# Contiguous loads and stores, x's halves first in the queue, block 1's modulation within chunk 0, and two instead of three experts between the last block's halves

## The diff under test

x, the up and the down weights, and the output lie in memory in pieces, each contiguous, so that a transfer reads or writes one contiguous stretch. The two halves of block 0 and then block 1 are first on SyncE's queue; the conditioning is loaded ahead of the modulation's weight on ScalarE's queue. The zeros of the filler matmuls are a constant and no longer a tile that VectorE clears; 12 and 1 of these matmuls are issued and not 10 and 7. VectorE multiplies x's halves before it takes the reciprocal. The small Silu activation that followed the square root is gone. Block 1's modulating matmul stands inside chunk 0, behind the first half's second pass, and VectorE's work on it ahead of chunk 0's product. At the end, the second half follows two experts behind the first, and the first half's first two passes no longer wait for the low half.

```diff
@@ -44,14 +44,14 @@
-LAG = 3
+LAG = 2
...
-WARM_BEFORE = 10
-WARM_BETWEEN = 7
+WARM_BEFORE = 12
+WARM_BETWEEN = 1
@@ -145,7 +145,7 @@
-        zeros = hid_lo[:, RING - 1, 0:HALF]
+        zeros = nc.const_aps.tensor(0.0, [128, HALF], F32).bitcast(F32R)
@@ -209,6 +208,10 @@
+        def in_dram(pieces, i):
+            return pieces[i * C:(i + 1) * C, :]
@@ -230,18 +233,17 @@
-            sp.dma_start(cond_router[:], cond_rows_in).then_inc(in_cond, 16)
-                sp.dma_start(x[:, half(h)], xT[:, half(h)]).then_inc(in_x0[h], 16)
-            sp.dma_start(up_w[:, 2 * C:4 * C], w_up[:, 2 * C:4 * C]).then_inc(in_up_s[1], 16)
-            sp.dma_start(x[:, tok(1)], xT[:, tok(1)]).then_inc(in_x[1], 16)
-            sp.dma_start(up_w[:, 4 * C:SH], w_up[:, 4 * C:SH]).then_inc(in_up_s[2], 16)
+                sp.dma_start(x[:, half(h)], in_dram(x_halves, h)).then_inc(in_x0[h], 16)
+            sp.dma_start(x[:, tok(1)], in_dram(x_blocks, 0)).then_inc(in_x[1], 16)
+            sp.dma_start(up_w[:, 2 * C:4 * C], in_dram(w_up_pairs, 1)).then_inc(in_up_s[1], 16)
+            sp.dma_start(up_w[:, 4 * C:SH], w_up_shared).then_inc(in_up_s[2], 16)
-                sp.dma_start(x[:, tok(b)], xT[:, tok(b)]).then_inc(in_x[b], 16)
-            sp.dma_start(down_w[:, 0:SD], w_down[:, 0:SD]).then_inc(in_down_s, 16)
-            sp.dma_start(up_w[:, SH:], w_up[:, SH:]).then_inc(in_up_r, 16)
-            sp.dma_start(down_w[:, SD:], w_down[:, SD:]).then_inc(in_down_r, 16)
+                sp.dma_start(x[:, tok(b)], in_dram(x_blocks, b - 1)).then_inc(in_x[b], 16)
+            sp.dma_start(down_w[:, 0:SD], w_down_shared).then_inc(in_down_s, 16)
+            sp.dma_start(up_w[:, SH:], w_up_routed).then_inc(in_up_r, 16)
+            sp.dma_start(down_w[:, SD:], w_down_routed).then_inc(in_down_r, 16)
@@ -252,26 +254,26 @@
                     gate_wide_in[m % GRING], 16)
             for b in range(NB - 1):
                 sp.wait_ge(acc_taken, NB + b + 1)
-                sp.dma_start(outT[:, tok(b)], result[:, tok(b)]).then_inc(out_done, 16)
+                sp.dma_start(in_dram(out_blocks, b), result[:, tok(b)]).then_inc(out_done, 16)
             sp.wait_ge(acc_taken, 2 * NB)
-            sp.dma_start(outT[:, last_half(0)], result[:, last_half(0)]).then_inc(out_done, 16)
+            sp.dma_start(in_dram(out_blocks, NB - 1)[:, half(0)], result[:, last_half(0)]).then_inc(out_done, 16)
             sp.wait_ge(out_done, 16 * (NB + 1))
         @block.scalar
         def _(act):
+            act.dma_start(cond_router[:], cond_rows_in).then_inc(in_cond, 16)
             act.dma_start(mod_w[:], w0).then_inc(in_mod_w, 16)
-            act.dma_start(up_w[:, 0:2 * C], w_up[:, 0:2 * C]).then_inc(in_up_s[0], 16)
+            act.dma_start(up_w[:, 0:2 * C], in_dram(w_up_pairs, 0)).then_inc(in_up_s[0], 16)
             def copy(out, in_):
                 return nc.scalar.activation(out, in_, ACT.Copy)
             act.wait_ge(eps_ready, 1)
-            nc.scalar.activation(table[:, 0:1], eps[0:1, :], ACT.Sqrt)
+            nc.scalar.activation(table[:], eps[0:1, :], ACT.Sqrt)
             act.wait_ge(demod_mm, 1)
             nc.scalar.activation(demod_root[:], demod_ps, ACT.Sqrt, bias=eps[:]).then_inc(demod_root_done, 1)
-            nc.scalar.activation(table[:, 1:2], eps[0:1, :], ACT.Silu)
             def up_high(piece, at, count):
@@ -339,7 +341,7 @@
-            act.dma_start(outT[:, last_half(1)], result[:, last_half(1)]).then_inc(out_done, 16)
+            act.dma_start(in_dram(out_blocks, NB - 1)[:, half(1)], result[:, last_half(1)]).then_inc(out_done, 16)
@@ -350,19 +352,18 @@
-            nc.vector.memset(zeros.bitcast(F32), 0.0).then_inc(zeros_ready, 1)
-            dve.wait_ge(demod_root_done, 1)
-            nc.vector.reciprocal(demod[:], demod_root[:]).then_inc(demod_ready, 1)
+            dve.wait_ge(demod_root_done, 1)
+            nc.vector.reciprocal(demod[:], demod_root[:]).then_inc(demod_ready, 1)
@@ -383,6 +384,8 @@
                 sub(x1_lo[:, half(h)], x1[:, half(h)], x1_hi[:, half(h)]).then_inc(x1_lo_dve, 1)
             dve.wait_ge(cond_rows_mm, 1)
             nc.vector.tensor_copy(cond_rows[:], cond_rows_ps).then_inc(cond_rows_done, 1)
+            rescale(tok(1), mod_ps[1], BPB, 3)
+            residual(tok(1), mod_ps[1], 3)
             def wide(ap):
                 return ap.unsqueeze(2).broadcast_to([128, TILES, E])
@@ -451,7 +454,7 @@
                 dve.wait_ge(act_done, n + 1)
                 dve.wait_ge(mul_ready, n + 1)
                 mult(hidden[:, n % RING, :], activated[:, n % ARING, :], up_ps[:, 2 * (n % 2) + 1, :]).then_inc(hidden_done, 1)
-                if n + 1 < NB:
+                if 0 < n < NB - 1:
                     rescale(tok(n + 1), mod_ps[n + 1], (n + 1) * BPB, n + 3)
                     residual(tok(n + 1), mod_ps[n + 1], n + 3)
                 gate_step(gates_later)
@@ -587,7 +590,6 @@
                 for _ in range(times):
                     nc.tensor.matmul(acc_ps[:, 1, 0:HALF], zeros[:, 0:128], zeros, start=True, stop=True)
-            pe.wait_ge(zeros_ready, 1)
             keep_busy(WARM_BEFORE)
             pe.wait_ge(squares_ready, 2)
@@ -625,6 +627,9 @@
                         pe.wait_ge(up_lo_s, 1)
                         for out, weights in zip(outs, (w1, w3)):
                             nc.tensor.matmul(out, up_lo[:, weights], x1_hi[:, half(h)], start=False, stop=False)
+                        if h == 0:
+                            pe.wait_ge(xy_pool, 1)
+                            modulated(1)
                         pe.wait_ge(x1_lo_dve, h + 1)
                         for out, weights, ready in zip(outs, (w1, w3), (pre_ready, mul_ready)):
                             last = nc.tensor.matmul(out, up_hi[:, weights], x1_lo[:, half(h)], start=False, stop=True)
@@ -728,17 +733,20 @@
                 three_passes(routed_ps[m % 6], up_hi[:, w1], up_lo[:, w1],
                              x1_hi[:, tok(b)], x1_lo[:, tok(b)]).then_inc(pre_ready, 1)
+            def wait_routed_low(b, e):
+                if e in POOL_EXPERTS:
+                    pe.wait_ge(lo_pool, POOL_LOWS + len(POOL_EXPERTS) * b + pool_experts(e))
+                else:
+                    pe.wait_ge(lo_dve, NS - POOL_LOWS + (E - len(POOL_EXPERTS)) * b + e + 1 - pool_experts(e))
+
             def routed_down(b, e):
                 if e == 0:
                     pe.wait_ge(acc_taken, NB + b - 1)
                 pe.wait_ge(hi_done, NS + E * b + e + 1)
-                if e in POOL_EXPERTS:
-                    pe.wait_ge(lo_pool, POOL_LOWS + len(POOL_EXPERTS) * b + pool_experts(e))
-                else:
-                    pe.wait_ge(lo_dve, NS - POOL_LOWS + (E - len(POOL_EXPERTS)) * b + e + 1 - pool_experts(e))
                 if b == NB - 1:
                     last_block_down(e)
                     return
+                wait_routed_low(b, e)
                 down(acc_ps[:, b % 2, :], bass.ds(SD + e * C, C), e % RING, e == 0, e == E - 1)
             def last_half_down(h, e):
@@ -746,8 +754,12 @@
                 if h == 1 and e == 0:
                     pe.wait_ge(acc_taken, 2 * NB - 1)
                 weights = bass.ds(SD + e * C, C)
-                last = three_passes(last_ps[h], down_hi[:, weights], down_lo[:, weights], hid_hi[:, e % RING, half(h)],
-                                    hid_lo[:, e % RING, half(h)], first=e == 0, last=e == E - 1)
+                upper, lower = hid_hi[:, e % RING, half(h)], hid_lo[:, e % RING, half(h)]
+                nc.tensor.matmul(last_ps[h], down_hi[:, weights], upper, start=e == 0, stop=False)
+                nc.tensor.matmul(last_ps[h], down_lo[:, weights], upper, start=False, stop=False)
+                if h == 0:
+                    wait_routed_low(NB - 1, e)
+                last = nc.tensor.matmul(last_ps[h], down_hi[:, weights], lower, start=False, stop=e == E - 1)
                 if e == E - 1:
                     last.then_inc(last_down, 1)
@@ -785,12 +797,17 @@
+    x_rows = a["x"].reshape(N, C)
-        "xT": a["x"].reshape(N, C).T,
+        "x_halves": x_rows[:BLK].reshape(2, HALF, C).transpose(0, 2, 1).reshape(2 * C, HALF),
+        "x_blocks": x_rows[BLK:].reshape(NB - 1, BLK, C).transpose(0, 2, 1).reshape((NB - 1) * C, BLK),
-        "w_up": np.concatenate([shared_up, routed_up]).T,
-        "w_down": down.reshape(C, (CH + E) * C),
+        "w_up_pairs": shared_up[:4 * C].reshape(2, 2 * C, C).transpose(0, 2, 1).reshape(2 * C, 2 * C),
+        "w_up_shared": shared_up[4 * C:].T,
+        "w_up_routed": routed_up.T,
+        "w_down_shared": down[:, :CH].reshape(C, CH * C),
+        "w_down_routed": down[:, CH:].reshape(C, E * C),
```

More of the change, by code:

```diff
@@ L81, with build @@
 POOL_LOWS = sum(low_on_pool(n) for n in range(NS))
-def build(nc, xT, cond_rows_in, w0, w_up, w_down, small_rows, outT):
+def build(nc, x_halves, x_blocks, cond_rows_in, w0, w_up_pairs, w_up_shared, w_up_routed, w_down_shared, w_down_routed, small_rows, out_blocks):
```

(7 more changed lines are left out.)

## The computation

```python
# x (64, 32, 128), cond (64, 128); every product is float32
ys = cond / sqrt(128)
d = rsqrt(einsum('bi,io->bo', ys * ys, W * W) + 1e-8)
x = x + einsum('bsi,io->bso', x * ys[:, None, :], W) * d[:, None, :]       # modulation
# mixture: 2 shared experts of 256 (four chunks of 128 here), 8 routed ones of 128, two picked for each token
for e in range(2):
    h = silu(x @ s_w1[e].T) * (x @ s_w3[e].T)
    shared += h @ s_w2[e].T / 2
s = sigmoid(concat(x, cond) @ W_router.T)            # top 2 of s + bias, gates = s / sum of the picked
for e in range(8):
    routed += gelu(x @ r_w1[e].T) @ r_w2[e].T * gates[:, e]
out = x + (shared + routed) / 4
```

## Where the time went without the edit

| what | value |
|---|---|
| median of 3 runs | 97.33 us (97.06 to 97.46) |
| the profiled execution: its time | 97.19 us |
| the profiled execution: its span | 94.8 us |
| TensorE (PE) busy | 89.9 us, 95% of the span |
| VectorE, ScalarE, GpSimd busy | 72.2, 67.5, 43.6 us |
| TensorE in the chain that ended last | 89% of the span |
| filler matmuls on zeros | 10 from 1.18 (2.50 us), 7 from 4.01 (1.60 us) |
| half-block (256-column) passes | 0.115 us each at the head, 0.11 at the tail |
| last matmul before the tail's wait | starts 88.79, the next one 89.40 |
| granted clock over the span | 1.0 |

### One profiled run, no edit

The page is one execution under the profiler, slowest core; times in us unless marked ns, Lnnn a source line. Parts: engine busy times, 40 slices in busy tenths (PEclk is TensorE's granted clock), DMA queues, the critical chain, the costliest instruction groups (busy, mean ns, idle before and its releaser), DMA issues.

```text
span 94.8 us, 1343 instructions
## 1 busy us (share of the span) xinstructions
PE 89.9 (95%) x419; PEld 73.3 (77%) x419; DVE 72.2 (76%) x129; ACT 67.5 (71%) x120; POOL 43.6 (46%) x47
## 2 busy tenths in 40 slices
PE   5997999999999999999999999999999999999880
PEld 5976766887778878888888888888888888889770
DVE  1358599999649999972799969799687978699530
ACT  2664679796797649659888788778778877879300
POOL 3134999925008999775050550514513432505500
PEclk9999999999999999999999999999999999999999
DMA  1999800000000000149886676554567657400111
GB/s 45 246 277 354 353 17 0 0 0 7 0 0 0 3 0 0 31 126 318 302 301 200 221 185 204 200 179 187 205 182 182 204 199 205 175 0 36 74 55 55
DMA packets 7397, 12.64 MB, mean 133 GB/s; under 512 B 960, under 2 KB 1984, under 8 KB 7392
## 3 DMA queue, kind: packets, MB, share of 16 engines
q1 hardware_dynamic: 6960, 12.24, 39.6%
q10 hardware_dynamic: 432, 0.33, 1.0%
HBM read 11.45 MB, written 1.11 MB: 133 GB/s over the span
## 4 chain that ended last, share of the span: by engine, by line
PE 89%; DVE 2%; ACT 2%; issue 2%; POOLq 1%; POOL 1%; DVEq 0%
PE up_ps L576 12%; PE up_ps L580 12%; PE up_ps L577 12%; PE acc_ps L576 11%; PE acc_ps L580 11%; PE acc_ps L577 11%; PE acc_ps L588 4%; PE misc_ps L580 2%; PE misc_ps L576 2%; PE misc_ps L577 2%; PE misc_ps L583 2%; POOLq L86 1%; POOL hid_lo L507 1%; PE misc_ps L671 1%; PE misc_ps L672 1%
## 5 line engine op out<-in xcount | busy, mean ns | idle before, releaser
L507 POOL TENSOR_TENSOR hid_lo<-hidden,hid_hi 128x512 fp32r<-128x512 f32 x20 | 25.9, 1296 | 39.0 <-ACT hid_hi L267 39.0
L576 PE MATMUL up_ps<-x_hi,up_hi 128*128 128x512 f32 x50 | 21.1, 423 | 0.0
L576 PE MATMUL acc_ps<-hid_hi,down_hi 128*128 128x512 f32 (+1 forms) x56 | 20.1, 359 | 0.3 <-POOL hid_lo L507 0.3
L580 PE MATMUL acc_ps<-hid_hi,down_lo 128*128 128x512 f32 (+1 forms) x56 | 20.2, 360 | 0.0
L577 PE MATMUL acc_ps<-hid_lo,down_hi 128*128 128x512 f32 (+1 forms) x56 | 20.1, 359 | 0.0
L580 PE MATMUL up_ps<-x_hi,up_lo 128*128 128x512 f32 x50 | 19.8, 396 | 0.0
L577 PE MATMUL up_ps<-x_lo,up_hi 128*128 128x512 f32 x50 | 19.6, 392 | 0.0
L267 ACT ACTIVATE hid_hi<-hidden 128x512 fp32r<-128x512 f32 x28 | 17.5, 625 | 2.5 <-DVE hidden L348 2.5
L335 ACT ACTIVATE up_ps<-up_ps 128x512 f32<-128x512 f32 x20 | 11.6, 582 | 5.5 <-PE up_ps L580 5.5
L348 DVE TENSOR_TENSOR hidden<-activated,up_ps 128x512 f32<-128x512 f32 x16 | 10.9, 681 | 3.4 <-ACT activated L297 2.1
L297 ACT ACTIVATE activated<-up_ps 128x512 f32<-128x512 f32 x16 | 9.5, 593 | 5.2 <-PE up_ps L580 4.0
(11 more groups left out here) (106 smaller groups left out, 127.1 us busy)
## 6 DMA issues: line engine op xcount, KB each, us to landing
gate_wide<-gate_dram SPq DMA_DIRECT2D x32, 256.0 KB, 3.6
x<-xT SPq DMA_DIRECT2D x3, 256.0 KB, 5.0
outT<-xy SPq DMA_DIRECT2D x3, 256.0 KB, 3.5
up_w<-w_up SPq DMA_DIRECT2D x1, 512.0 KB, 6.3
down_w<-w_down SPq DMA_DIRECT2D x1, 512.0 KB, 7.0
x<-xT SPq DMA_DIRECT2D x2, 128.0 KB, 3.3
up_w<-w_up SPq DMA_DIRECT2D x1, 256.0 KB, 5.2
down_w<-w_down SPq DMA_DIRECT2D x1, 256.0 KB, 5.4
```

Source lines behind the costliest of these rows:

```text
L507: return nc.gpsimd.tensor_tensor(out, full, upper, ALU.subtract)
L576: nc.tensor.matmul(out, w_hi, v_hi, start=first, stop=False)
L580: return nc.tensor.matmul(out, w_lo, v_hi, start=False, stop=last)
```

## Timing with the edit

Slower: a run takes 0.73% more time than it did.

The changed kernel takes 98.33 us (median of 22 executions, 96.99 to 99.13), the kernel before, timed beside it, 97.31 us (22 executions, 96.98 to 97.61). It is slower; the ratio is 1.0073, 95% interval 1.0052 to 1.0094. The ratio leaves out executions more than 1.5% above the fastest of the same kernel, and since the changed kernel's own times are scattered over 2.1 us, its ratio is smaller than that of the medians, 98.33 / 97.31 = 1.010. The profiled execution took 97.92 us with a span of 95.7, against 97.19 and 94.8.

The account below looks back on a forecast made before the run. TensorE, busy 95% of the span, was taken to bound the kernel, so only head and tail could gain: 0.9 + 0.3 - 0.1 + 0.5 = 1.6 us, from 97.33 to 95.7 us, range 94.9 to 96.9.

Parts of the forecast that it names:

- The conditioning load moves to ScalarE's queue and costs nothing there.: Head: loading the conditioning on ScalarE's queue, so that x's halves are first in their queue, was to cost nothing.
- First modulating matmul at about 4.7, 0.9 us earlier: Head: with x landing at about 4.1 and one filler left, this matmul starts at 4.7, not 5.61; gain 0.9 us.
- Block 1's modulation fills gaps in chunk 0, 0.3 us: Head, 8.09 to 9.87: twelve half-size matmuls take 1.78 us but need 1.38; block 1's modulation fills the gap, gaining 0.3 us.
- forecast sum of 1.1: Head: the terms 0.9 + 0.3 - 0.1 us, for the earlier matmul, the filled gap and the Silu table.
- The late Silu table, 0.1 us: Head: the Silu table load moves from an idle stretch to the first Silu; 0.1 us taken back.
- The layout moves the same bytes and gives nothing: Loads and stores: contiguous layout moves the same bytes in the same 1 KB and 2 KB rows per partition; gain nothing.
- The tail, 0.5 us: Tail: with a lag of two, more work precedes the wait for expert 6's low half; TensorE's stall goes, gaining 0.5 us.
- The rival: Head: fewer fillers raise the clock later, late Silu table delays a weight split; 2 us or more lost, 98.0; slower 0.09.

## Looking back

### Why the prediction was wrong

The prediction said 95.7 us, 94.9 to 96.9; the kernel takes 98.33 us against 97.31 before.

**Main cause.** TensorE stays at its lower clock, 1.2 GHz, until about 12.4 us into the span, where in the kernel before it was at 2.4 GHz from about 6.3. Block 0's twelve half passes and block 1's modulation last from 7.74 to 12.31, 4.57 us, against 2.64 us before, and this outweighs all that the change saves. What keeps the clock down is a pause of 0.39 us between the filler matmuls and the demodulation matmul, the first real one: with two fillers more in the pause, and nothing else altered, the kernel took 95.82 us; with the same two fillers behind the pause 98.18 us. The pause comes from the change of the loads: with the conditioning's load put back on SyncE's queue it is gone, and three of four executions took 95.0 to 95.3 us. The fourth took 98.31; in it x came later, a pause of 0.48 us stood before the modulation, and the clock rose at about 13.3. That the fillers behind the pause were cut from seven to one has probably a part in it: with seven there again and the pause left in, six of ten executions took 95.52 to 97.17 us, and four 98.68 to 98.90. How much a pause weighs against the work behind it stays open.

**The step that failed: "The conditioning load moves to ScalarE's queue and costs nothing there."** It lands at about 3.16 and not 2.69, and the modulation's weight, pushed to second place, at 3.69; before, VectorE could square it at 2.95. The demodulation matmul moved from 3.7 to 4.06, past the end of the fillers at 3.67. I had looked at x's arrival only, and not at whether the fillers still reach to the next real matmul. The forecast therefore counted the twelve half passes of chunk 0 at 0.115 us each, and they took about 0.215. The same step delays the first piece of the up weights, now third on ScalarE's queue: ScalarE waits for it until 6.02, where with the conditioning's load put back it rounds that piece at 4.42.

**First modulating matmul at about 4.7, 0.9 us earlier: partly wrong.** It came at 5.07, 0.54 us earlier. The late loads and the lower clock share in this: with the same loads and two fillers more in the pause, where the clock was up, it started 0.40 us earlier still (4.46 against 4.86 by the timelines). That x comes earlier was right: its halves land in 2.3 us where I took 3.3.

**Block 1's modulation fills gaps in chunk 0, 0.3 us: not seen.** At the lower clock there is no gap to fill, and with the clock up (the run with two fillers more in the pause) the modulation waited 0.68 us for GpSimd's product of block 1, and chunk 1 began at 10.60 against 10.73. GpSimd starts that product at 7.26, behind the low part of the late piece of the up weights; with the conditioning's load put back it starts at 6.25. So the head gave 0.13 us of its forecast sum of 1.1 in that execution, although its clock was up: a total near the forecast does not make this term right. Its low span, 93.9 against 94.8, is that 0.13, 0.59 between the start of chunk 1 and VectorE's last addition (as much as with the tail's change alone) and 0.2 of a faster last store.

**The late Silu table, 0.1 us: not on the path.** The table load ran from 8.19 to 9.47 while ScalarE waited for chunk 0, whose passes ended at about 12.1.

**The layout moves the same bytes and gives nothing: slightly wrong.** Both traces have 7,397 packets and 12.64 MB, but the last store lands in 1.7 us and not in 1.9. With the tail's change alone it was still 1.9. Whether it is the layout was not measured alone. The faster landing of x's halves goes with their place in the queue: behind the conditioning's load they took 3.0 us in the new layout, and 3.0 to 3.3 in the old.

**The tail, 0.5 us: right.** With the second half two experts behind the first and the low half awaited later, and nothing else changed, the kernel took 96.74 us against 97.30, and in the changed kernel TensorE no longer stops there.

**The rival.** "The clock rises later, since fewer filler matmuls run before it", 98.0 us, is near what happened, and I gave slower only 0.09. The rows already showed a matmul at half speed at 5.61, the clock rising within the stage that I changed, and the change cuts the fillers from 17 to 13. That deserved a look at where the fillers end against where the next matmul can start, and a far larger chance. The reason given was incomplete, though: 15 fillers in all did not bring the rise forward as 12 ahead of the demodulation matmul and 3 behind it, and did as 14 and 1. The late Silu table, its other reason, was not on the path.

### What to carry to other kernels

Filler matmuls that raise TensorE's clock must reach to the first real matmul; whenever a load on that path moves, compare the fillers' end with the time at which that matmul's operand is there, and let them overlap by more than the jitter of the load (the squares that this matmul waits for started between 3.67 and 3.89 us in four traces with these loads). Read the clock from the time of one matmul of a known shape, in each stage, and not from the busy share. When a kernel's executions scatter by 2% and those of the kernel before by 0.6%, look for a clock that rises at a different time in each.

### What the runs showed of the hardware

Two small fillers moved the kernel by 2.5 us by the medians (98.33 to 95.82), through the clock: the twelve fillers take 2.90 us and the fourteen 3.22, and no load and no other engine's work ahead of the rise differs by more than 0.05 us.

The granted clock of the windows and of the whole span was 1.00 in stretches in which TensorE plainly ran at 1.2 GHz (a pair of 256-column passes in 0.43 us and not 0.23). Of the changed kernel's 22 executions three have 0.96 to 0.97 over the span (98.63, 98.83 and 99.13 us), and others as long (98.69 and 98.85) have 1.00.

The executions of one program can differ by more than the 0.6 us of the kernel before: the changed kernel's range from 96.99 to 99.13 us, and with the conditioning's load put back one program gave 95.00 and 98.31. The Trainium skill, page "TensorE: Matmul & The Clock Gate", section "Part 1: The HAM clock gate", says that the hardware's watch on TensorE's activity runs freely and does not start anew with a kernel, so that the point of the rise varies from run to run. The spread agrees with that, but does not show it, as each kernel was traced once. The rises seen in these single executions lie at about 4.1, 6.3, 8.3, 9.3, 12.4 (twice) and 13.3 us, in kernels that differ by a few fillers or a load's place.

A pause before the rise did harm and later ones did not: with two fillers more ahead of the demodulation matmul, TensorE waited 0.89 and 0.68 us after the clock had risen, and its next passes took the short time.
